# A decayed-key path on eight cores: two scratch reads made in place, one cast moved from GpSimd to ScalarE

## The chip, the cores and the metric

One Trainium2 chip, all 8 cores, one launch. Each core computes its own slice of the sequence and no core talks to another. The metric is the device time of the slowest core, in microseconds (us).

## What is computed

The input x is 2 sequences of 16384 tokens with 1024 features. A gated linear attention block and a channel-mixing block each sit between layer norms, with a residual around each. The part that the change touches is the first one:

```python
q = jax.nn.silu(x @ Wq.T)
f = jax.nn.sigmoid(x @ Wk.T)
log_f = jax.nn.log_sigmoid(f)
k = 1.0 - f
v = x @ Wv.T
...
def step(S, inp):
    q_t, k_t, v_t, g_t = inp
    S = jnp.exp(g_t)[..., :, None] * S + k_t[..., :, None] * v_t[..., None, :]
    o_t = jnp.einsum('bhk,bhkv->bhv', q_t, S)
    return (S, o_t)
...
x = x + _layernorm(_L0_attn_ref(_layernorm(x, axis=-1), ...), axis=-1)
x = x + _layernorm(_L0_ffn_ref(_layernorm(x, axis=-1), ...), axis=-1)
```

There are 8 heads of 128 features each. The scan over tokens keeps a 128x128 state for each head, in which each key feature decays by its own gate.

## The kernel before, in words

Each core takes 4096 tokens and 256 warm-up tokens ahead of them, so 4352 tokens: 17 tiles of 256 (`TILE`). Features lie on partitions and tokens on the free axis. All large matmuls are three bf16 products of a split operand (a high part `_h` and the remainder `_l`).

There are two stages. Stage A (up to about 2640 us) computes projections and attention and writes the attention output to DRAM. Stage B reads it back, projects it and does the channel mixing. The change is in stage A alone.

A tile has two chunks of 128 tokens (`CH`): an even one and an odd one. For each chunk:

- `a_prep` makes the decayed queries and keys. VectorE runs 8 scans, one for each head (L331), that sum the log gates into `b_sb`. ScalarE takes `ebq` = exp(b+44) (L335) and `ebk` = exp(-b-44) (L338). VectorE multiplies the query by `ebq` into `tmp` (L341), casts it to `qt_h` (L345) and subtracts for `qt_l` (L347). GpSimd multiplies the key by `ebk` into the same `tmp` (L351), ScalarE casts that to `kt_h` (L355), and GpSimd subtracts for `kt_l` (L358). ScalarE then takes 8 exponentials of the chunk's remaining decay into `ebq` (L363, one a head), and GpSimd multiplies the key by that into `tmp` (L368), casts it to `kx_h` (L371) and subtracts for `kx_l` (L373). `kx` is what the next chunk needs of this one.
- `a_vproj` projects the values of the chunk on TensorE (L401), and VectorE moves them out of PSUM in four pieces of 512 columns (L409, L411, L413, L416).
- `a_gla` forms the 128x128 score blocks of each head within the chunk (L447) and, against the chunk before, with `kx` (L480). VectorE masks and splits the scores (L458, L461, L463) and scales and splits those of the chunk before (L492, L495). TensorE multiplies by the values into `p_O` (L515, L532). ScalarE moves the result out (L548).

Every engine runs its instructions in the order in which the program emits them, and waits on semaphores that count finished instructions of each engine. There is no planner. Within a tile's turn the order is: `a_bc` of the new tile, `a_prep` of the even chunk, `a_prep` of the odd chunk, `a_vproj` and `a_gla` of the even chunk, `a_vproj` of the odd one, `a_ln` and `a_wk` of the new tile, `a_gla` of the odd chunk, `a_wq` and `a_stats`. So on VectorE both chunks' scans and query work stand ahead of the first value move and the first score split.

`tmp` is one buffer. The names `qt_fh` and `kt_fh` both stand for it, and the `kx` product is put there too. `b_sb`, `ebq` and `ebk` are also single. Waits that keep these apart:

- The first scan of a chunk waits until ScalarE has finished everything emitted for it so far, the exponentials L363 of the chunk before in the same tile among them (they read `b_sb`).
- L351 waits for `ev_qt` (the end of L347), since `tmp` still holds the query until then.
- L363 waits for `ev_qtmul` (the end of L341), which was the last reader of `ebq`, and stands behind L355 on ScalarE.
- L335 of the next chunk waits for `ebq_free`, the end of L368.
- L341 of the next chunk waits for `tmp_free`, the end of L373.

Of the kernel before, what the change touches and what calls it, by code (L numbers as in the profile page):

```python
# [6 lines left out]
F32 = mybir.dt.float32  # L7
# [85 lines left out]
def build_program(tok, warm, debug=False):  # L93
# [164 lines left out]
    for nm in ("wk", "wq", "wv"):  # L258
        wA[nm + "h"] = ctxA.enter_context(nc.sbuf_tensor(nm + "h", [128, NCH, D], BF16))
        wA[nm + "l"] = ctxA.enter_context(nc.sbuf_tensor(nm + "l", [128, NCH, D], BF16))  # L260
    x_sb = ctxA.enter_context(nc.sbuf_tensor("x_sb", [128, NCH, TILE], F32))
    tmp = ctxA.enter_context(nc.sbuf_tensor("tmp", [128, H, CH], F32))
    qt_fh = tmp[:]
    kt_fh = tmp[:]
    ln_h = ctxA.enter_context(nc.sbuf_tensor("ln_h", [128, NCH, TILE], BF16))
    ln_l = ctxA.enter_context(nc.sbuf_tensor("ln_l", [128, NCH, TILE], BF16))
    k_sb = ctxA.enter_context(nc.sbuf_tensor("k_sb", [128, H, TILE], F32))
# [27 lines left out]

    st = {
        "x_free": ("V", 0),
        "tmp_free": ("G", 0),
        "fq_free": [("V", 0), ("V", 0)],
        "k_free": ("G", 0),  # L300
        "g_free": ("V", 0),
# [20 lines left out]
    def a_prep(gc):  # L322
        q, cc = gc // 2, gc % 2
        tsl = slice(cc * CH, (cc + 1) * CH)
        par = gc % 2
        tpar = gc % 3
        fpar = q % 2
        aq = at[q]
        for h in range(H):
            wv = [aq["ev_g"], ("V", C["V"]), ("S", C["S"])] if h == 0 else ()  # L330
            op("vector", lambda e, h=h, tsl=tsl: e.tensor_tensor_scan(  # L331
                b_sb[:, h, :], g_sb[:, h, tsl], g_sb[:, h, tsl], 0.0, ALU.add, ALU.bypass),
               wait=wv, inc=[("V", 1)], nop=True)
        ev_b = ev("V")
        ev_ebq = op("scalar", lambda e: e.activation(out=ebq[:], in_=b_sb[:], func=AF.Exp,  # L335
                                                     bias=b_p44[:, 0:1]),
                    wait=[ev_b, st["ebq_free"], ("S", C["S"])], inc=[("S", 1)])
        ev_ebk = op("scalar", lambda e: e.activation(out=ebk[:], in_=b_sb[:], func=AF.Exp,  # L338
                                                     bias=b_m44[:, 0:1], scale=-1.0),
                    wait=[ev_b, st["ebk_free"]], inc=[("S", 1)])  # L340
        op("vector", lambda e, tsl=tsl, fpar=fpar: e.tensor_tensor(  # L341
            qt_fh, fq_sb[:, fpar, :, tsl], ebq[:], ALU.mult),
           wait=[aq["ev_q"], ev_ebq, st["tmp_free"], ("V", C["V"])], inc=[("V", 1)])
        ev_qtmul = ev("V")
        op("vector", lambda e, par=par: e.tensor_copy(qt_h[:, par], qt_fh),  # L345
           wait=[st["qt_free"][par], ("V", C["V"])], inc=[("V", 1)])
        op("vector", lambda e, par=par: e.tensor_tensor(qt_l[:, par], qt_fh, qt_h[:, par],  # L347
                                                        ALU.subtract),
           wait=[("V", C["V"])], inc=[("V", 1)])
        ev_qt = ev("V")  # L350
        op("gpsimd", lambda e, tsl=tsl: e.tensor_tensor(kt_fh, k_sb[:, :, tsl], ebk[:],  # L351
                                                        ALU.mult),
           wait=[aq["ev_k"], ev_ebk, ev_qt, ("G", C["G"])], inc=[("G", 1)])
        ev_ktmul = ev("G")
        ev_kth = op("scalar", lambda e, par=par: e.activation(  # L355
            out=kt_h[:, par], in_=kt_fh, func=AF.Copy),
            wait=[st["kt_free"][par], ev_ktmul, ("S", C["S"])], inc=[("S", 1)])
        op("gpsimd", lambda e, par=par: e.tensor_tensor(kt_l[:, par], kt_fh, kt_h[:, par],  # L358
                                                        ALU.subtract),
           wait=[ev_kth, ("G", C["G"])], inc=[("G", 1)])  # L360
        ev_kt = ev("G")
        for h in range(H):
            op("scalar", lambda e, h=h: e.activation(  # L363
                out=ebq[:, h, :], in_=b_sb[:, h, :], func=AF.Exp, scale=-1.0,
                bias=b_sb[:, h, CH - 1:CH]),
               wait=[ev_qtmul, ev_b, ("S", C["S"])], inc=[("S", 1)])
        ev_ebx = ev("S")
        ev_kxmul = op("gpsimd", lambda e, tsl=tsl: e.tensor_tensor(  # L368
            qt_fh, k_sb[:, :, tsl], ebq[:], ALU.mult),
           wait=[ev_ebx, ev_kt, ev_qt, ("G", C["G"])], inc=[("G", 1)])  # L370
        op("gpsimd", lambda e, tpar=tpar: e.tensor_copy(kx_h[:, tpar], qt_fh),  # L371
           wait=[st["kx_free"][tpar], ("G", C["G"])], inc=[("G", 1)])
# [12 lines left out]
        prep.setdefault(gc, {}).update(
            dict(ev_b=ev_b, ev_qt=ev_qt, ev_kt=ev_kt, par=par, tpar=tpar))
# [646 lines left out]
```

How the kernel before makes its waits and increments, by code:

```python
        def closure(e, fn=fn, waits=waits, incs=tuple(incs), nop=nop):  # L51
            for sem, v in waits:
                e.wait_ge(sem, v)
            if nop:
                e.engine_nop()
            ins = fn(e)
            for sem, k in incs:
                ins.then_inc(sem, k)
# [11 lines left out]
        def closure(e, waits=waits):  # L70
            for sem, v in waits:
                e.wait_ge(sem, v)
```

## Time and profile before

| what | us |
|---|---|
| median of two runs (lowest, highest) | 6044.57 (5975.21, 6113.92) |
| the profiled execution's own time | 5801.5 |
| its span, slowest core (core 5) | 5800.0 |
| spans of the other cores | 5778.2 to 5795.4 |
| mean granted clock of TensorE, as a share of full speed | 0.791 (core 5), 0.790 to 0.795 (all) |
| TensorE busy, core 5 | 3500.2 (60% of the span) |
| VectorE busy | 1900.8 (33%) |
| ScalarE busy | 1023.0 (18%) |
| GpSimd busy | 550.9 (9%) |

Times inside the profile are microseconds from the span's start on the slowest core. The own time and the span of the profiled execution differ by 1.5 us, which lies around the span. The profile page calls TensorE PE, VectorE DVE, ScalarE ACT, GpSimd POOL and SyncE SP. In a row of a timeline the columns are start, duration, engine, line, operation, output<-inputs, shapes and count, and in brackets the idle time of that engine before the row with what ended it.

### The profile page before, as it was taken

To read this page: it belongs to the slowest core of one execution; us is meant where nothing else is said; L and a number is where in the kernel's file an instruction comes from. 1 tells how busy PE (TensorE), PEld (TensorE's weight loads), DVE (VectorE), ACT (ScalarE), POOL (GpSimd) and SP (SyncE) were. 2 spreads that over 40 slices of the span, in tenths; PEclk is the share of its full clock that TensorE was granted. 3 is DMA by queue.
4 is the path that set the end of the run, shared out by engine and by line. 5 is a ranking of instruction groups with operands and counts; after the bars stand their busy time and mean duration, and the time that the engine had idled before them with its cause. 6 is when DMAs were issued, how large, how long until landed. Compare 5 with 4: busy or idle time off the path is not lost.

```text
span 5800.0 us, 65921 instructions; the slowest of 8 cores (5778.2 to 5800.0 us)
## 1 busy us (share of the span) xinstructions
PE 3500.2 (60%) x26608; PEld 2628.2 (45%) x26608; DVE 1900.8 (33%) x1944; ACT 1023.0 (18%) x1563; POOL 550.9 (9%) x273
## 2 busy tenths in 40 slices
PE   0566666666666666662066666766566675656675
PEld 0344444444444444441044455544445554444554
DVE  1233333333333333333123332333332323333233
ACT  0222222222222222221011011111101111111110
POOL 1111111111111111111300000000000000000000
PEclk9777777777777777775577788877778887777887
DMA  2000000000000000001200000000000000000000
GB/s 81 25 14 15 15 14 15 15 15 15 15 15 15 15 15 15 15 8 47 85 21 15 22 22 12 12 22 22 22 22 22 8 15 22 22 22 22 22 7 9
DMA packets 114736, 121.84 MB, mean 21 GB/s; under 512 B 3683, under 2 KB 107270, under 8 KB 114438
## 3 DMA queue, kind: packets, MB, share of 16 engines
q1 hardware_dynamic: 114438, 117.63, 6.6%
q8 instruction: 216, 3.54, 0.2%
q14 instruction: 82, 0.67, 0.0%
HBM read 83.00 MB, written 34.62 MB: 20 GB/s over the span
## 4 chain that ended last, share of the span: by engine, by line
PE 53%; DVE 25%; ACT 7%; DMA 6%; issue 5%; POOL 3%; DVEq 1%; ACTq 0%; POOLq 0%; SPq 0%
PE p_pj L250 40%; PE p_st L231 4%; PE p_pj L401 4%; DVE b_sb L331 3%; PE p_O L515 1%; PE p_O L532 1%; DMA oB<-o_scr 1%; DMA outT<-x_sb 1%; DVE r_a L207 1%; ACT ebq L363 1%; POOL o_pair L764 1%; DVE p_A L458 1%; PE p_A L480 1%; DVE A_l L463 1%; DVE A_h L461 1%
## 5 line engine op out<-in xcount | busy, mean ns | idle before, releaser
L250 PE MATMUL p_pj<-o_pair,woh 128*128 128x256 bf16 x2176 | 429.7, 304 | 545.3 <-POOL o_pair L764 312.6
L250 PEld LDWEIGHTS p_pj<-o_pair,woh 128*128 128x128 bf16 x2176 | 233.6, 108 | 609.6 <-issue 560.7
L231 PE MATMUL p_st<-x_sb,onesc 128*1 128x256 f32 x544 | 171.5, 486 | 475.6 <-ACT oB L898 272.1
L250 PE MATMUL p_pj<-ln_h,wkh 128*128 128x256 bf16 x1088 | 311.6, 286 | 199.6 <-DVE ln_l L614 199.6
L250 PE MATMUL p_pj<-xk_h,wv2h 128*128 128x256 bf16 x1088 | 313.4, 288 | 119.1 <-DVE xk_l L822 119.1
L250 PE MATMUL p_pj<-o_pair,wol 128*128 128x256 bf16 x1088 | 329.6, 303 | 0.0
L231 PEld LDWEIGHTS p_st<-x_sb,onesc 128*1 128x1 f32 x544 | 53.3, 101 | 592.8 <-issue 561.5
L250 PE MATMUL p_pj<-xk_l,wv2h 128*128 128x256 bf16 x1088 | 313.8, 288 | 0.0
L250 PE MATMUL p_pj<-xr_h,wrh 128*128 128x256 bf16 x1088 | 297.6, 274 | 25.2 <-DVE xk_l L939 25.2
L250 PE MATMUL p_pj<-xk_h,wv2l 128*128 128x256 bf16 x1088 | 312.6, 287 | 0.0
L250 PE MATMUL p_pj<-ln_l,wkh 128*128 128x256 bf16 x1088 | 311.2, 286 | 0.0
L250 PE MATMUL p_pj<-ln_h,wkl 128*128 128x256 bf16 x1088 | 310.5, 285 | 0.0
L250 PE MATMUL p_pj<-ln_h,wqh 128*128 128x256 bf16 x1088 | 307.1, 282 | 2.5 <-ACT fq_sb L649 2.5
L250 PE MATMUL p_pj<-ln_l,wqh 128*128 128x256 bf16 x1088 | 307.6, 283 | 0.0
L250 PE MATMUL p_pj<-ln_h,wql 128*128 128x256 bf16 x1088 | 306.6, 282 | 0.0
L250 PE MATMUL p_pj<-xr_l,wrh 128*128 128x256 bf16 x1088 | 297.5, 273 | 0.0
L250 PE MATMUL p_pj<-xr_h,wrl 128*128 128x256 bf16 x1088 | 297.4, 273 | 0.0
L250 PE MATMUL p_pj<-xk_h,wk2l 128*128 128x256 bf16 x1088 | 296.6, 273 | 0.0
L250 PE MATMUL p_pj<-xk_h,wk2h 128*128 128x256 bf16 x1088 | 296.6, 273 | 0.0
L250 PE MATMUL p_pj<-xk_l,wk2h 128*128 128x256 bf16 x1088 | 296.6, 273 | 0.0
L480 PE MATMUL p_A<-qt_h,kx_h 128*128 128x128 bf16 x264 | 71.5, 280 | 371.1 <-DVE A_l L463 371.1
L762 POOL CAST o_pair<-oB 128x2048 bf16<-128x2048 f32 x17 | 32.1, 1889 | 2504.5 <-DMA oB<-o_scr 2504.5
(176 smaller groups left out, 7892.3 us busy)
## 6 DMA issues: line engine op xcount, KB each, us to landing
x_sb<-xT SPq DMA_DIRECT2D x17, 1024.0 KB, 5.5
o_scr<-o_stage SPq DMA_DIRECT2D x68, 256.0 KB, 2.3
oB<-o_scr SPq DMA_DIRECT2D x17, 1024.0 KB, 5.4
xB<-xT SPq DMA_DIRECT2D x17, 1024.0 KB, 5.4
outT<-x_sb SPq DMA_DIRECT2D x16, 1024.0 KB, 4.7
wstage<-wkT SPq DMA_DIRECT2D x8, 512.0 KB
wstage<-wqT SPq DMA_DIRECT2D x8, 512.0 KB
wstage<-wvT SPq DMA_DIRECT2D x8, 512.0 KB
```

Of the source, the lines that this page charges most:

```text
L207: op("vector", lambda e: e.reciprocal(r_a[:], r_t0[:]), wait=[("S", C["S"])], inc=[("V", 1)], nop=True)
L231: op("tensor", lambda e, ci=ci: e.matmul(p_st[0:1, 0:TILE], onesc[:], x_ap[:, ci, :], start=(ci == 0), stop=(ci == NCH - 1)), wait=wv if c ...
L250: e.matmul(bank[:, 0:TILE], wop[:, ci, dj * 128:(dj + 1) * 128], xop[:, ci, :], start=first, stop=last),
L331: op("vector", lambda e, h=h, tsl=tsl: e.tensor_tensor_scan(b_sb[:, h, :], g_sb[:, h, tsl], g_sb[:, h, tsl], 0.0, ALU.add, ALU.bypass), wa ...
L363: op("scalar", lambda e, h=h: e.activation(out=ebq[:, h, :], in_=b_sb[:, h, :], func=AF.Exp, scale=-1.0, bias=b_sb[:, h, CH - 1:CH]), wait ...
L401: e.matmul(bank[:], lnop[:, ci, tsl], wop[:, ci, half * 512:(half + 1) * 512], start=first, stop=last),
L458: op("vector", lambda e, bank=bank: e.tensor_tensor(bank[:], bank[:], mask4[:], ALU.mult), wait=[ev_Amm[g4], ("V", C["V"])], inc=[("V", 1)])
L461: op("vector", lambda e, bank=bank, Ah=Ah: e.tensor_copy(Ah[:], bank[:]), wait=[("V", C["V"])], inc=[("V", 1)])
L463: op("vector", lambda e, bank=bank, Ah=Ah, Al=Al: e.tensor_tensor(Al[:], bank[:], Ah[:], ALU.subtract), wait=[("V", C["V"])], inc=[("V", 1)])
L480: e.matmul(bank[:, (h - 4 * g4) * 128:(h - 4 * g4 + 1) * 128], kop[:, xpar, h, :], qop[:, h, :], start=first, stop=last),
L515: e.matmul(obank[:, (h - 4 * g4) * 128:(h - 4 * g4 + 1) * 128], vop[:, par, h, :], aop[:, (h - 4 * g4) * 128:(h - 4 * g4 + 1) * 128], star ...
L532: e.matmul(obank[:, (h - 4 * g4) * 128:(h - 4 * g4 + 1) * 128], vop[:, ppar, h, :], axop[:, g4, (h - 4 * g4) * 128:(h - 4 * g4 + 1) * 128] ...
```

## The change

The scratch buffer `tmp` is gone. The query product overwrites `ebq`, the key product overwrites `ebk`, and the `kx` product overwrites `ebq` again. The waits follow: GpSimd's key product no longer waits for the end of the query split (`ev_qt`); ScalarE's eight exponentials wait for `ev_qt` in place of `ev_qtmul`; `ebq` is free for the next chunk at the end of the `kx_l` subtraction, not at the end of the `kx` product; `ebk` is free at the end of the `kt_l` subtraction. `tmp_free` is gone with the buffer. And the cast to `kx_h` is done by ScalarE (an activation with Copy) where GpSimd did it; GpSimd's `kx_l` subtraction waits for it. Nothing of stage B changes. Lines behind L261 move up by 3 or 4.

```diff
-    tmp = ctxA.enter_context(nc.sbuf_tensor("tmp", [128, H, CH], F32))
-    qt_fh = tmp[:]
-    kt_fh = tmp[:]
...
-            qt_fh, fq_sb[:, fpar, :, tsl], ebq[:], ALU.mult),
-           wait=[aq["ev_q"], ev_ebq, st["tmp_free"], ("V", C["V"])], inc=[("V", 1)])
+            ebq[:], fq_sb[:, fpar, :, tsl], ebq[:], ALU.mult),
+           wait=[aq["ev_q"], ev_ebq, ("V", C["V"])], inc=[("V", 1)])
...
-        op("vector", lambda e, par=par: e.tensor_copy(qt_h[:, par], qt_fh),
+        op("vector", lambda e, par=par: e.tensor_copy(qt_h[:, par], ebq[:]),
...
-        op("gpsimd", lambda e, tsl=tsl: e.tensor_tensor(kt_fh, k_sb[:, :, tsl], ebk[:],
+        op("gpsimd", lambda e, tsl=tsl: e.tensor_tensor(ebk[:], k_sb[:, :, tsl], ebk[:],
                                                         ALU.mult),
-           wait=[aq["ev_k"], ev_ebk, ev_qt, ("G", C["G"])], inc=[("G", 1)])
+           wait=[aq["ev_k"], ev_ebk, ("G", C["G"])], inc=[("G", 1)])
...
-               wait=[ev_qtmul, ev_b, ("S", C["S"])], inc=[("S", 1)])
+               wait=[ev_qt, ev_b, ("S", C["S"])], inc=[("S", 1)])
...
-            qt_fh, k_sb[:, :, tsl], ebq[:], ALU.mult),
-           wait=[ev_ebx, ev_kt, ev_qt, ("G", C["G"])], inc=[("G", 1)])
-        op("gpsimd", lambda e, tpar=tpar: e.tensor_copy(kx_h[:, tpar], qt_fh),
-           wait=[st["kx_free"][tpar], ("G", C["G"])], inc=[("G", 1)])
-        op("gpsimd", lambda e, tpar=tpar: e.tensor_tensor(kx_l[:, tpar], qt_fh,
+            ebq[:], k_sb[:, :, tsl], ebq[:], ALU.mult),
+           wait=[ev_ebx, ("G", C["G"])], inc=[("G", 1)])
+        ev_kxh = op("scalar", lambda e, tpar=tpar: e.activation(
+            out=kx_h[:, tpar], in_=ebq[:], func=AF.Copy),
+            wait=[st["kx_free"][tpar], ev_kxmul, ("S", C["S"])], inc=[("S", 1)])
+        op("gpsimd", lambda e, tpar=tpar: e.tensor_tensor(kx_l[:, tpar], ebq[:],
                                                           kx_h[:, tpar], ALU.subtract),
-           wait=[("G", C["G"])], inc=[("G", 1)])
+           wait=[ev_kxh, ("G", C["G"])], inc=[("G", 1)])
         ev_kx = ev("G")
         st["kx_ready"][tpar] = ev_kx
-        st["ebq_free"] = ev_kxmul
-        st["ebk_free"] = ev_ktmul
+        st["ebq_free"] = ev_kx
+        st["ebk_free"] = ev_kt
         st["k_free"] = ("G", C["G"])
-        st["tmp_free"] = ev_kx
```

How the instructions stand on GpSimd in the first chunk of a tile and the start of the second, before, with the semaphores that each waits for (S counts ScalarE's instructions, G GpSimd's, V VectorE's):

```order
L351 TENSOR_TENSOR tmp<-k_sb,ebk 128x1024 [waits G,S,V]
L358 TENSOR_TENSOR kt_l<-tmp,kt_h 128x1024 [waits S,G]
L368 TENSOR_TENSOR tmp<-k_sb,ebq 128x1024 [waits S,G,V]
L371 CAST kx_h<-tmp 128x1024 [waits G]
L373 TENSOR_TENSOR kx_l<-tmp,kx_h 128x1024 [waits G]
L351 TENSOR_TENSOR tmp<-k_sb,ebk 128x1024 [waits G,S,V]
```

The same place on GpSimd after the change:

```order
L347 TENSOR_TENSOR ebk<-k_sb,ebk 128x1024 [waits G,S]
L354 TENSOR_TENSOR kt_l<-ebk,kt_h 128x1024 [waits S,G]
L364 TENSOR_TENSOR ebq<-k_sb,ebq 128x1024 [waits S,G]
L370 TENSOR_TENSOR kx_l<-ebq,kx_h 128x1024 [waits S,G]
L347 TENSOR_TENSOR ebk<-k_sb,ebk 128x1024 [waits G,S]
```

The cast has gone from GpSimd's row, no product waits for VectorE (V) any more, and the last subtraction now waits for ScalarE (S).

ScalarE at the same place before:

```order
L335 ACTIVATE ebq<-b_sb,b_p 128x1024
L338 ACTIVATE ebk<-b_sb,b_m 128x1024
L355 ACTIVATE kt_h<-tmp 128x1024
L363 ACTIVATE ebq<-b_sb 128x128 x8
L335 ACTIVATE ebq<-b_sb,b_p 128x1024
```

And after the change:

```order
L331 ACTIVATE ebq<-b_sb,b_p 128x1024
L334 ACTIVATE ebk<-b_sb,b_m 128x1024
L351 ACTIVATE kt_h<-ebk 128x1024
L359 ACTIVATE ebq<-b_sb 128x128 x8
L367 ACTIVATE kx_h<-ebq 128x1024
L331 ACTIVATE ebq<-b_sb,b_p 128x1024
```

One activation more stands between the eight exponentials and the next chunk's first exponential. The orders of VectorE, TensorE and SyncE are what they were.

## Rows read from the trace of the kernel before

**Rows 1.** Waits of stage A (0 to 2640 us): total us, times, longest

```profile
PE p_A L480 <- DVE A_l L463: 365.7, 64, 18.7
...
PE p_O L515 <- DVE A_l L463: 18.7, 1, 18.7
```

**Rows 2.** TensorE timeline, the same wait in one tile

```profile
1309.20 0.26 PE L480 MATMUL p_A<-qt_h,kx_h 128*128 128x128 bf16 x1 [18.39 <-DVE A_l L463]
```

**Rows 3.** The chain that ended last, same tile: start us, us, what

```profile
1290.88 7.67 DVE b_sb L331 x8
...
1298.73 1.16 ACT ebq L335
1300.12 1.24 DVE tmp L341
```

**Rows 4.** VectorE timeline, same tile

```profile
1273.97 2.84 DVE L331 TENSOR_TENSOR_SCAN b_sb<-g_sb 128x128 f32<-128x128 f32 x8
1279.68 1.22 DVE L341 TENSOR_TENSOR tmp<-fq_sb,ebq 128x1024 f32<-128x1024 f32 x1 [2.87 <-ACT ebq L335]
1281.01 0.69 DVE L345 CAST qt_h<-tmp 128x1024 bf16<-128x1024 f32 x1
1281.81 1.22 DVE L347 TENSOR_TENSOR qt_l<-tmp,qt_h 128x1024 bf16<-128x1024 f32 x1
...
1302.25 1.23 DVE L347 TENSOR_TENSOR qt_l<-tmp,qt_h 128x1024 bf16<-128x1024 f32 x1
1303.58 0.69 DVE L409 CAST vt_h<-p_pj 128x512 bf16<-128x512 f32 x1
```

**Rows 5.** ScalarE timeline, same tile

```profile
1279.35 1.14 ACT L338 ACTIVATE ebk<-b_sb,b_m 128x1024 f32<-128x1024 f32 x1
1285.67 1.06 ACT L355 ACTIVATE kt_h<-tmp 128x1024 bf16<-128x1024 f32 x1 [5.18 <-POOL tmp L351]
1286.82 3.85 ACT L363 ACTIVATE ebq<-b_sb 128x128 f32<-128x128 f32 x8
...
1299.79 1.13 ACT L338 ACTIVATE ebk<-b_sb,b_m 128x1024 f32<-128x1024 f32 x1
...
1315.85 0.60 ACT L548 ACTIVATE o_stage<-p_O 128x512 f32<-128x512 f32 x1 [4.74 <-PE p_O L532]
```

**Rows 6.** GpSimd timeline, same tile

```profile
1283.18 2.35 POOL L351 TENSOR_TENSOR tmp<-k_sb,ebk 128x1024 f32<-128x1024 f32 x1 [57.35 <-DVE qt_l L347]
1286.93 2.12 POOL L358 TENSOR_TENSOR kt_l<-tmp,kt_h 128x1024 bf16<-128x1024 f32 x1 [1.41 <-ACT kt_h L355]
1290.94 2.50 POOL L368 TENSOR_TENSOR tmp<-k_sb,ebq 128x1024 f32<-128x1024 f32 x1 [1.89 <-PE p_A L447]
1293.57 1.04 POOL L371 CAST kx_h<-tmp 128x1024 bf16<-128x1024 f32 x1
1294.75 2.12 POOL L373 TENSOR_TENSOR kx_l<-tmp,kx_h 128x1024 bf16<-128x1024 f32 x1
1303.62 2.34 POOL L351 TENSOR_TENSOR tmp<-k_sb,ebk 128x1024 f32<-128x1024 f32 x1 [6.75 <-DVE qt_l L347]
```

**Rows 7.** VectorE timeline, the first four scans of the odd chunk singly

```profile
1290.88 0.42 DVE L331 TENSOR_TENSOR_SCAN b_sb<-g_sb 128x128 f32<-128x128 f32 x1 [7.85 <-ACT ebq L363]
1291.22 2.49 DVE L331 TENSOR_TENSOR_SCAN b_sb<-g_sb 128x128 f32<-128x128 f32 x1
1293.65 1.24 DVE L331 TENSOR_TENSOR_SCAN b_sb<-g_sb 128x128 f32<-128x128 f32 x1
1294.81 2.33 DVE L331 TENSOR_TENSOR_SCAN b_sb<-g_sb 128x128 f32<-128x128 f32 x1
```

**Rows 8.** Stage B, GpSimd and VectorE beside each other, then L916's durations in ns

```profile
3807.70 4.07 POOL L764 TENSOR_TENSOR o_pair<-oB,o_pair 128x2048 bf16<-128x2048 f32 x1
3811.18 2.74 DVE L916 TENSOR_TENSOR scr<-ln 128x2048 f32<-128x2048 f32 x1
L916 DVE TENSOR_TENSOR scr<-ln x17: 2292/2386/2814, 2971.8 to 5678.5; 128x2048 f32<-128x2048 f32 x17
```

More of the change, by code:

```diff
@@ L297, in build_program @@
         "x_free": ("V", 0),
-        "tmp_free": ("G", 0),
         "fq_free": [("V", 0), ("V", 0)],
@@ L341, in a_prep @@
         op("vector", lambda e, tsl=tsl, fpar=fpar: e.tensor_tensor(
-            qt_fh, fq_sb[:, fpar, :, tsl], ebq[:], ALU.mult),
-           wait=[aq["ev_q"], ev_ebq, st["tmp_free"], ("V", C["V"])], inc=[("V", 1)])
+            ebq[:], fq_sb[:, fpar, :, tsl], ebq[:], ALU.mult),
+           wait=[aq["ev_q"], ev_ebq, ("V", C["V"])], inc=[("V", 1)])
         ev_qtmul = ev("V")
-        op("vector", lambda e, par=par: e.tensor_copy(qt_h[:, par], qt_fh),
+        op("vector", lambda e, par=par: e.tensor_copy(qt_h[:, par], ebq[:]),
            wait=[st["qt_free"][par], ("V", C["V"])], inc=[("V", 1)])
-        op("vector", lambda e, par=par: e.tensor_tensor(qt_l[:, par], qt_fh, qt_h[:, par],
+        op("vector", lambda e, par=par: e.tensor_tensor(qt_l[:, par], ebq[:], qt_h[:, par],
                                                         ALU.subtract),
@@ L350, in a_prep @@
         ev_qt = ev("V")
-        op("gpsimd", lambda e, tsl=tsl: e.tensor_tensor(kt_fh, k_sb[:, :, tsl], ebk[:],
+        op("gpsimd", lambda e, tsl=tsl: e.tensor_tensor(ebk[:], k_sb[:, :, tsl], ebk[:],
                                                         ALU.mult),
-           wait=[aq["ev_k"], ev_ebk, ev_qt, ("G", C["G"])], inc=[("G", 1)])
+           wait=[aq["ev_k"], ev_ebk, ("G", C["G"])], inc=[("G", 1)])
         ev_ktmul = ev("G")
         ev_kth = op("scalar", lambda e, par=par: e.activation(
-            out=kt_h[:, par], in_=kt_fh, func=AF.Copy),
+            out=kt_h[:, par], in_=ebk[:], func=AF.Copy),
             wait=[st["kt_free"][par], ev_ktmul, ("S", C["S"])], inc=[("S", 1)])
-        op("gpsimd", lambda e, par=par: e.tensor_tensor(kt_l[:, par], kt_fh, kt_h[:, par],
+        op("gpsimd", lambda e, par=par: e.tensor_tensor(kt_l[:, par], ebk[:], kt_h[:, par],
                                                         ALU.subtract),
```

## The prediction

> **What bounds the kernel now.** I read the page first: TensorE is the busiest engine at 60% of the span, so the end is set where TensorE waits. Then the waits of stage A: the longest repeated one is TensorE before the first L480 matmuls, for the score split A_l on VectorE [rows 1]. The 64 are two a chunk; the long one is the even chunk's first, 16 times, and in the tile that I follow it is 18.39 us, from 1290.8 to 1309.2 [rows 2]. A 17th of the same kind stands in the first tile, before L515, since that chunk has no predecessor [rows 1]. So I read the chain that ended last through this tile: eight scans of the odd chunk on VectorE, ScalarE's ebq, then the query product, its cast and its subtraction on VectorE, then the value moves and the splits, in order [rows 3, 4]. What moves the end of the odd chunk's L347, at 1302.25 + 1.23 = 1303.48, moves TensorE. GpSimd is on no piece of it by name, but two things tie it in: the odd scans wait for ScalarE's eight exponentials, which stand behind kt_h, which waits for GpSimd's L351; and the scans beside GpSimd are slow.
>
> That slowness is the main reading. The even chunk's eight scans take 2.84 us, with GpSimd idle [rows 4, 6]. The odd chunk's take 7.67 [rows 3]. Taken singly, scan 1 takes 0.42; scan 2 takes 2.49 and ends at 1293.71, 0.27 behind the end of GpSimd's product at 1293.44; scan 3 takes 1.24 and ends 0.28 behind GpSimd's cast; scan 4 takes 2.33 and ends 0.27 behind kx_l [rows 6, 7]. So a scan that comes second does nothing until the GpSimd instruction is over, and one scan slips in between two of them. The other side is there too: the GpSimd product that came while scan 1 ran took 2.50, where the odd chunk's key product, free of this, took 2.34, so it worked from about 1291.10, 0.2 before scan 1's recorded end [rows 6, 7]. In stage B a two-input subtraction on VectorE that overlaps GpSimd's last 0.59 us takes 2.74, against 2.29 at the least [rows 8]. But the value move L409, which reads PSUM, takes its 0.69 with GpSimd's L351 running all the while [rows 4, 6].
>
> **The change, part by part.** I follow the tile in absolute times. It is repeated 17 times.
>
> *Even chunk, key product.* It drops the wait for ev_qt. ebk ends at 1280.49 [rows 5], and GpSimd follows ScalarE 0.20 behind (kt_h ends 1286.73, kt_l starts 1286.93 [rows 5, 6]), so it is issued at 1280.69 instead of 1283.18. The query product runs until 1280.90 and reads two SBUF tensors, as a scan does. By the 0.2 above GpSimd starts to work at 1280.70 and ends at 1283.05 (2.35), 2.48 earlier than before.
>
> *Even chunk, query cast and subtraction.* These now come second. How the cast fares beside GpSimd, the trace doesn't show: no L345 runs beside it. Bounds: 0, as with the PSUM cast L409, or the full hold, as with the scans. I take the full hold, since L345 does 1024 columns in 0.69 and L409 512 in 0.69 [rows 4]: the SBUF cast runs at twice the pace, so it reads or writes over more paths than L409 does, and a second path is what the scans seem to lose to GpSimd. Released at 1283.05, it ends 0.69 - 0.14 later (the scan ends 0.28 behind the release, alone it takes 0.42), at 1283.60. The subtraction follows 0.10 behind: 1283.70 to 1284.93, against 1283.03 before: 1.90 later.
>
> The Trainium skill ("SBUF — State Buffer", section "Who interferes with whom") says that VectorE and GpSimd share one pair of SBUF ports as an exclusive lock for a whole instruction, and that a VectorE instruction takes it with two SBUF inputs or, as a cast can, in a two-port mode. The rows on the scans agree (2.49, 1.24 and 2.33 against 0.42); for the cast no run here shows it. By its rule the sum is the one below; were the cast left free, the first rival.
>
> *Even chunk, exponentials.* kt_h runs 0.14 behind the key product (1285.53 to 1285.67 before): 1283.19 to 1284.25. The eight exponentials now wait for ev_qt: 1284.93 + 0.20 = 1285.13, where they started at 1286.82 [rows 5]. Gain 1.69. kt_l, issued at 1284.45, gets in when the subtraction lets go (1284.73) and ends at 1286.85, before 1289.05, which nobody needs: TensorE's L447 scores are split only after 1306.
>
> *Odd chunk, scans.* They start 1.69 earlier, at 1289.19, with the kx product beside them to 1291.75. Then the moved cast: ScalarE has it from 1291.89 to 1292.95 (1.06, the price of kt_h [rows 5]) and is idle there. GpSimd, which took 1.04 for it, stands empty, and scans 3 to 6 run free (0.345 apart, 2.84 for eight). kx_l is issued at 1293.15, holds the pair from 1293.22 to 1295.34; scan 7 ends at 1295.62 and scan 8 at 1295.97. Before: 1298.55. One hold of the cast (0.9) is gone: 2.56 earlier in all.
>
> *Odd chunk, ebq.* It now waits for kx_l's end (1295.34, seen at 1295.54), but also for the scans (1296.17): the new wait is hidden by 0.6. Were kx_l to come behind all the scans instead, these would end at 1294.1 and kx_l at about 1296.0, so ebq starts at 1296.2 either way.
>
> *Odd chunk, query work.* All shifted by 2.56: the query product from 1297.56 to 1298.79, ebk ends at 1298.36 (1299.79 + 1.13 before [rows 5]). The key product is issued at 1298.56, works from 1298.59 and ends at 1300.93 (2.34). Before, it stood behind the subtraction and beside the PSUM moves, where it held nobody. Now the cast is held: it ends at 1301.48, and the subtraction runs from 1301.58 to 1302.81. Before: 1303.48. So of 2.56 us, 1.89 go back, and 0.67 are left.
>
> *Behind it.* The value moves and splits read PSUM and run beside GpSimd unhindered, as before; they and TensorE come 0.67 earlier. The odd chunk's kx_h is on ScalarE ahead of the output move L548. The exponentials end at about 1306.9, the kx product at 1309.5, kx_h at 1310.7; L548 comes at 1315.2, after 4.74 us of idle before [rows 5]: hidden. Nothing else waits: kx_l of the odd chunk is needed a tile later. tmp's disappearance costs and gives no time by itself. Stage B and the weight loads are untouched.
>
> **Sum.** 17 x 0.67 = 11 us. On the profiled execution's own time, 5801.5 - 11 = 5790. The two runs had a median of 6044.57, 4.2% above that execution, with 2.3% between them; nothing in the profile says where the changed kernel falls in that spread, so I carry the ratio: 5790 / 5801.5 = 0.998, and 6044.57 x 0.998 = 6033. A difference under 2%, 121 us, is about what a measurement of this kernel can't tell from none.
>
> **The rivals.**
>
> *The cast is not held* (0.20). Even: the cast ends at 1281.70, the subtraction waits for 1283.05 and ends at 1284.14; the exponentials start behind kt_h at 1284.35, 2.47 earlier than before; the scans end 3.34 earlier. Odd: key product to 1300.15, subtraction done at 1301.24, 2.24 earlier than 1303.48. 17 x 2.24 = 38: own time 5763, by ratio 6005. For it: L409 beside L351. Against it: the pace of L345.
>
> *Nothing of the query work is held* (0.07), so that GpSimd alone gives way: 3.34 x 17 = 57, own time 5745, by ratio 5985. Against it: the scans and L916 [rows 7, 8].
>
> *GpSimd's kt_l gets in ahead of the query subtraction* (0.07): slower. kt_l is issued 1.40 behind the key product's end (0.14 + 1.06 + 0.20), the subtraction 0.65 behind it. If a released cast takes over 1.3 us and not 0.55, kt_l is first and holds the subtraction for its 2.12. Even: the subtraction ends at 1283.05 + 1.40 + 2.12 + 1.09 = 1287.66, the exponentials start at 1287.86, 1.04 later than before; less the 0.87 of the scans, 0.17 later. Odd: the key product ends at 1303.66, kt_l at 1307.18, the subtraction at 1308.27: 4.79 later than before. 17 x 4.79 = 81: own time 5883, by ratio 6129. For it: GpSimd has won each time in the scans. Against it: 0.75 us of margin.
>
> The unlikely largest gain (every term at its best) is 57 us, 1.0%: the change has no way to 2% in stage A unless TensorE's gap of 18.39 closed by 7 us a tile.
>
> **How the numbers follow.** Forecast 0.63, rivals 0.20, 0.07 and 0.07, anything else 0.03. On the own time the cases span 5745 to 5883. By ratio they span 5985 to 6129, but the three known executions of one kernel already span 5801 to 6114, and the changed kernel's median may fall anywhere in it; so the range goes from 5755 (the first rival on the profiled level) to 6115 (the highest run of before). The likeliest case alone, by ratio from the median, holds 6010 to 6060. Faster by over 2%: 0.03; within 2%: 0.93; slower by over 2%: 0.04, for the third rival with a disturbed measurement.
>
> **What would show it.** Right: the even key product starts 0.2 behind ebk and ends near 2.55 us after it; the cast to qt_h lasts about 2.6 us in both chunks instead of 0.69; the exponentials start 1.7 earlier in the tile; the eight odd scans take about 6.8 us, with two long ones; ebq starts behind the scans, not behind kx_l; TensorE's gap before L480 shrinks by well under 1 us, or, measured from L331's first scan of the tile, L480 starts 0.67 earlier. Wrong: casts of 0.69 with a long subtraction (first rival); subtractions held by kt_l for 2 us or more (third); a gap before L480 that changes by over 3 us; any difference in stage B.

## Result and the profile after

The changed kernel takes 0.9939 of the time before, with an interval of [0.9914, 0.9963]: 0.6% faster, so the same by a bound of 2%, but more than the 0.998 that was forecast. The medians are 5977.64 us (35 runs) and 5982.79 us (34 runs); a good part of the runs of either kernel is disturbed on cores of one half of the chip, which the ratio and the spans and stages below leave out, so that eight of the kernels below stand on four of the eight cores or on six (c_after, e1, e13, e14; e5, e10 to e12). The profiled execution took 5773.94 us, 27.6 less than the 5801.5 before, where I had 5790.

The head of the page of the changed kernel, on its slowest core (core 1), with the row of the granted clock in 40 slices, and below it that row of the kernel before:

```profile
span 5772.1 us, 65888 instructions; the slowest of 8 cores (5740.8 to 5772.1 us)
PE 3457.4 (60%) x26608; PEld 2605.9 (45%) x26608; DVE 1914.7 (33%) x1944; ACT 1059.5 (18%) x1597; POOL 529.8 (9%) x239
PEclk9878878888887777885577788877778888778887
```

```profile
PEclk9777777777777777775577788877778887777887
```

TensorE does the same 26608 matmuls in 3457 us, 43 less than before. VectorE is busy 14 us longer (the held casts) and GpSimd 21 us less (it has one cast a chunk less). The mean clock is 0.800 to 0.805, where it was 0.790 to 0.795.

The waits of stage A (0 to 2640 us; total us, times, longest), which answer to [rows 1]:

```profile
PE p_A L476 <- DVE A_l L459: 403.5, 64, 21.8
PE p_O L511 <- DVE A_l L459: 20.0, 1, 20.0
DVE b_sb L327 <- ACT kx_h L367: 136.1, 17, 8.3
```

TensorE's wait that I called the bound is longer, not shorter: 403.5 against 365.7 us. And VectorE's odd scans wait for a new releaser, the moved cast. One tile shows both. Its rows of VectorE, of ScalarE and of GpSimd, in the tile whose first scan is at 1273.50, stand in place of [rows 4], [rows 5] and [rows 6]:

```profile
1273.50 2.84 DVE L327 TENSOR_TENSOR_SCAN b_sb<-g_sb 128x128 f32<-128x128 f32 x8
1279.14 1.23 DVE L337 TENSOR_TENSOR ebq<-fq_sb,ebq 128x1024 f32<-128x1024 f32 x1 [2.80 <-ACT ebq L331]
1280.47 2.65 DVE L341 CAST qt_h<-ebq 128x1024 bf16<-128x1024 f32 x1
1283.23 1.23 DVE L343 TENSOR_TENSOR qt_l<-ebq,qt_h 128x1024 bf16<-128x1024 f32 x1
1292.41 4.69 DVE L327 TENSOR_TENSOR_SCAN b_sb<-g_sb 128x128 f32<-128x128 f32 x8 [7.96 <-ACT kx_h L367]
1298.62 1.22 DVE L337 TENSOR_TENSOR ebq<-fq_sb,ebq 128x1024 f32<-128x1024 f32 x1 [1.52 <-ACT ebq L331]
1299.95 2.65 DVE L341 CAST qt_h<-ebq 128x1024 bf16<-128x1024 f32 x1
1302.70 1.23 DVE L343 TENSOR_TENSOR qt_l<-ebq,qt_h 128x1024 bf16<-128x1024 f32 x1
```

```profile
1284.60 3.86 ACT L359 ACTIVATE ebq<-b_sb 128x128 f32<-128x128 f32 x8 [0.83 <-DVE qt_l L343]
1291.15 1.06 ACT L367 ACTIVATE kx_h<-ebq 128x1024 bf16<-128x1024 f32 x1 [2.69 <-POOL ebq L364]
```

```profile
1280.16 2.42 POOL L347 TENSOR_TENSOR ebk<-k_sb,ebk 128x1024 f32<-128x1024 f32 x1 [57.47 <-ACT ebk L334]
1283.98 2.46 POOL L354 TENSOR_TENSOR kt_l<-ebk,kt_h 128x1024 bf16<-128x1024 f32 x1 [1.41 <-ACT kt_h L351]
1288.66 2.34 POOL L364 TENSOR_TENSOR ebq<-k_sb,ebq 128x1024 f32<-128x1024 f32 x1 [2.23 <-ACT ebq L359]
1292.41 2.34 POOL L370 TENSOR_TENSOR kx_l<-ebq,kx_h 128x1024 bf16<-128x1024 f32 x1 [1.41 <-ACT kx_h L367]
```

The same tile in us from its first scan, which makes the two kernels and my forecast comparable:

| event in the tile | before | forecast | after |
|---|---|---|---|
| even key product on GpSimd starts | 9.21 | 6.72 | 6.66 |
| even query cast, duration | 0.69 | 2.6 | 2.65 |
| even qt_l ends | 9.06 | 10.96 | 10.96 |
| eight exponentials start | 12.85 | 11.16 | 11.10 |
| odd scans start | 16.91 | 15.22 | 18.91 |
| odd scans end | 24.58 | 22.00 | 23.60 |
| odd query cast, duration | 0.69 | 2.6 | 2.65 |
| odd qt_l ends | 29.51 | 28.84 | 30.43 |
| TensorE restarts (L480, now L476) | 35.23 | 34.56 | 36.14 |

```profile
1309.64 0.27 PE L476 MATMUL p_A<-qt_h,kx_h 128*128 128x128 bf16 x1 [20.62 <-DVE A_l L459]
```

So within the tile the change makes the path 0.9 us longer, and by my sum the kernel would be 17 x 0.9 = 15 us slower. It is faster, so another thing than the path of this tile gives the gain. Means over the eight cores: from the first tile's first scan to the last's, 2353.6 us became 2339.2, and 16 tiles of stage B, which I had called untouched, went from 2700.8 to 2683.7. But for the first and last of a stage, most tiles have one of two lengths some 3 us apart, near 146.8 and 150.1 us in stage A, near 167.2 and 170.4 in stage B. Of stage A's tiles 44 of 112 are long before and 9 after, of stage B's 64 of 120 before and 25 after.

What differs between a long and a short tile is the clock. A long tile of stage A before, cut at 19.0, 42.9, 46.3 and 53.2 us from its first scan (the columns are the stretch, its length, the busy time and in brackets the number of instructions of TensorE, its weight loads, VectorE, ScalarE and GpSimd, then TensorE's granted clock as a share of 2.4 GHz, the busy share of the DMA engines and GB/s):

```profile
976.90:995.90 19.00, 15.72 (x76) 7.56 (x76) 8.08 (x13) 7.73 (x12) 6.50 (x3) 0.86 0.00 1
995.90:1019.80 23.90, 5.44 (x48) 4.96 (x48) 18.40 (x24) 7.05 (x12) 13.30 (x8) 0.50 0.00 0
1019.80:1023.20 3.40, 2.45 (x23) 2.26 (x24) 0.00 (x0) 0.63 (x1) 0.27 (x1) 0.50 0.26 77
1023.20:1030.10 6.90, 5.01 (x21) 2.20 (x20) 1.23 (x2) 2.91 (x4) 0.00 (x0) 0.50 0.14 42
```

The same cuts in the changed kernel's tile ahead of the one shown:

```profile
1126.75:1145.75 19.00, 15.50 (x76) 7.58 (x76) 8.03 (x12) 8.80 (x13) 7.02 (x4) 0.86 0.00 1
1145.75:1169.65 23.90, 5.44 (x48) 4.96 (x48) 19.04 (x25) 7.61 (x13) 11.58 (x5) 0.50 0.00 0
1169.65:1173.00 3.35, 1.83 (x28) 1.57 (x28) 0.00 (x0) 1.12 (x2) 0.00 (x0) 1.00 0.27 78
1173.00:1179.90 6.90, 5.01 (x26) 2.40 (x27) 1.23 (x2) 2.91 (x4) 0.00 (x0) 1.00 0.14 40
```

In both, TensorE stands from some 16 us into the tile until its restart, and the clock is at 1.2 GHz (0.50) from 19 us on. Before, it stays there until 46 or, as here, 53 us in nearly all tiles, although TensorE restarts at 35.2. After, it is back at 2.4 GHz at 43 us in 109 of 120 tiles, although TensorE restarts 0.9 us later. In the third row TensorE gets 28 matmuls done in 1.83 us of busy time, against 23 in 2.45. Added up over the whole tile, a long tile of stage A has 68 us of half speed and a short one 62 before, 64 and 59 after. In stage B a long tile has 66.7 us of half speed and a short one 58.7 (before), and 66.5 and 58.2 after: there the kinds of tile are the same in both kernels, only their numbers differ. The clock's return behind the gap is not all of it: the nine long tiles of stage A after the change have it at 43 us, too, and are at half speed more later on.

### The profile page after: what moved, and what is told of

It reads as the page before. It is cut to its first block, busy times and chain, and to the rows that moved or that the text cites. A ratio compares the mean times of both kernels' runs of the same rounds, so it can differ in the third digit from the quotient of the medians.

```text
span 5772.1 us, 65888 instructions; the slowest of 8 cores (5740.8 to 5772.1 us)
## 1 busy us (share of the span) xinstructions
PE 3457.4 (60%) x26608; PEld 2605.9 (45%) x26608; DVE 1914.7 (33%) x1944; ACT 1059.5 (18%) x1597; POOL 529.8 (9%) x239
## 4 chain that ended last, share of the span: by engine, by line
PE 51%; DVE 28%; ACT 7%; DMA 5%; issue 5%; POOL 2%; DVEq 1%; ACTq 0%; SPq 0%; POOLq 0%
PE p_pj L250 38%; PE p_st L231 4%; PE p_pj L397 3%; DVE b_sb L327 2%; DVE qt_h L341 2%; DVE r_a L207 2%; PE p_O L511 1%; PE p_O L528 1%; DMA outT<-x_sb 1%; ACT ebq L359 1%; PE p_bc L216 1%; PE p_A L476 1%; DVE p_A L454 1%; DVE A_l L459 1%; DVE A_h L457 1%
## 5 line engine op out<-in xcount | busy, mean ns | idle before, releaser
L476 PE MATMUL p_A<-qt_h,kx_h 128*128 128x128 bf16 x264 | 71.6, 281 | 408.9 <-DVE A_l L459 408.9
```

What stands on the lines that cost most here:

```text
L476: e.matmul(bank[:, (h - 4 * g4) * 128:(h - 4 * g4 + 1) * 128], kop[:, xpar, h, :], qop[:, h, :], start=first, stop=last),
```

## Experiments

For each kernel I give where TensorE restarts in a stage A tile; the time of 16 tiles of stage A (first value projection to the last); stage B (first high-part cast of `oB` to the end); and the mean span of the cores over all its runs. The stages are read from the one profiled execution of each kernel; among the eight kernels that have the short stage B by their edits (after, c_after, e1, e2, e4, e7 to e9) it spreads from 2866.6 to 2877.5. c_after is the changed kernel once more, on the chip of e5, e10 and e11; its ratio to the kernel before was 0.9956 [0.9911, 1.0001], which by itself isn't clear of 1:

> The changed kernel itself on the chip of this group, as the mark for the others: mean span of the four cores of an undisturbed die 5750 to 5765 us, stage A (first to last scan) 2339, stage B (16 tiles) 2673 to 2690, xk_l (L935) ending about 26.7 us in a stage B tile.

| kernel | restart | stage A | stage B | mean span |
|---|---|---|---|---|
| before | 35.24 | 2350.8 | 2893.6 | 5787 to 5791 |
| after | 36.14 | 2336.3 | 2875.9 | 5759.6 |
| c_after, the changed kernel on another chip | 36.17 | 2337.7 | 2874.0 | 5763.5 |
| e1, after + wait of the key product | 35.87 | 2337.2 | 2875.3 | 5753.7 |
| e2, after, scans not behind the cast | 34.46 | 2325.8 | 2872.8 | 5741.9 |
| e3, before + 0.8 us | 36.02 | 2335.7 | 2896.7 | 5775.6 |
| e4, after, cast back on GpSimd | 35.36 | 2356.1 | 2871.3 | 5779.7 |
| e5, before + 1.6 us | 36.82 | 2376.4 | 2892.4 | 5815.3 |
| e7, after + unused `tmp` | 36.14 | 2335.7 | 2866.6 | 5750.7 |
| e8, after, both waits set right | 32.51 | 2287.2 | 2877.5 | 5704.0 |
| e9, e2 + 0.8 us | 35.25 | 2340.1 | 2873.1 | 5758.7 |
| e10, before + 17 tiny memsets at the start | 35.24 | 2348.9 | 2894.1 | 5794.4 |
| e11, after + two tiny copies in stage B | 36.14 | 2336.7 | 2915.4 | 5800.9 |
| e12, before without a tiny copy in stage B | 35.22 | 2348.5 | 2878.2 | 5776.1 |
| e13, before + the cast's move alone | 36.07 | 2340.1 | 2896.2 | 5778.0 |
| e14, after + one wait instruction | 36.28 | 2338.3 | 2896.8 | 5781.1 |
| e15, before - one wait instruction | 35.09 | 2346.1 | 2878.9 | 5769.3 |

### Is it the early key product? (e1)

```diff
-           wait=[aq["ev_k"], ev_ebk, ("G", C["G"])], inc=[("G", 1)])
+           wait=[aq["ev_k"], ev_ebk, ev_qt, ("G", C["G"])], inc=[("G", 1)])
```

> The changed kernel with GpSimd's key product waiting for the end of the query subtraction again. Expected by the rows: cast 0.69 again, eight exponentials end at 16.7 us in the tile, kx_h on ScalarE at 20.5, odd scans start at 20.7 and end at 25.4, L480 at 36.1, the place of the changed kernel. Theory 'clock': same time as the changed kernel, 0.994 of before. Theory 'work' with the early key product as its cause: the gain is lost, ratio 1.000 to 1.003.

The even cast is back at 0.69, and the scans run from 20.59 to 25.27 us of the tile. TensorE restarts at 35.87, 0.63 later than before, and the kernel still has the whole gain in both stages. The early key product, on which I had built most of my sum, is worth nothing on balance: without it the exponentials start 1.7 us later and the odd cast takes 2.0 us less. That the casts are held hangs on it alone: 0.69 without it, 2.65 with it.

### What holds the odd scans? (e2)

```diff
-            wv = [aq["ev_g"], ("V", C["V"]), ("S", C["S"])] if h == 0 else ()
+            wv = [aq["ev_g"], ("V", C["V"]), st["b_free"]] if h == 0 else ()
...
+        st["b_free"] = ev_ebx
```

> The changed kernel with the first scan of a chunk waiting for the eight exponentials of the chunk before alone, no longer for all that ScalarE was given (the kx_h cast). Expected by the rows: odd scans start at 15.2 us in the tile and end near 22.0, L480 at 34.5 (1.6 us earlier than in the changed kernel). Theory 'work': 17 x 1.6 = 27 us faster than the changed kernel, ratio to before 0.989. Theory 'clock': not faster in proportion; L480 0.7 earlier than in the kernel before gives anything from 0.990 to 1.003, in steps of 3.4 us a tile.

The scans need only the eight exponentials (the last readers of `b_sb`), and now wait for these and not for everything that ScalarE has been given. VectorE's rows in the tile that begins at 1267.97:

```profile
1283.13 6.76 DVE L328 TENSOR_TENSOR_SCAN b_sb<-g_sb 128x128 f32<-128x128 f32 x8 [4.21 <-ACT ebq L360]
1292.74 2.65 DVE L342 CAST qt_h<-ebq 128x1024 bf16<-128x1024 f32 x1
1295.49 1.23 DVE L344 TENSOR_TENSOR qt_l<-ebq,qt_h 128x1024 bf16<-128x1024 f32 x1
```

The scans start 15.16 us into the tile and take 6.76, and qt_l ends at 28.75: my forecast for the changed kernel was 15.22, 6.78 and 28.84. So the durations and overlaps of the forecast were right, and the start of the scans was the one thing wrong in the tile.

### Is a delay by itself a gain? (e3, e5, e9)

Before + one repeat of the even chunk's first value move, on VectorE between the query work and the score splits; e5 repeats it twice, e9 adds it once to e2:

```diff
+        for _ in range(1 if cc == 0 else 0):
+            op("vector", lambda e, par=par: e.tensor_copy(vt_h[:, par, 0:4, :], p_pj[0][:]),
+               wait=[("V", C["V"])], inc=[("V", 1)])
```

> The kernel before, with one value move of the even chunk (L409, 0.69 us + 0.10) done twice, so that TensorE's restart at L480 comes 0.8 us later in each tile (36.0 us after the tile's first scan; 35.2 before, 36.1 in the changed kernel) and nothing else changes. Theory 'clock' (the gain comes from where TensorE restarts against the granted clock): the clock is back at full speed near 43 us and not 46.3 in most tiles, tiles of 150 us become rare, stage A is 10 to 20 us shorter, the time is 0.994 of before, as in the changed kernel. Theory 'work' (the gain comes from what the change takes off an engine or out of memory): the delay costs its length, 17 x 0.8 = 14 us, ratio 1.002.

> The kernel before with the value move L409 of the even chunk done three times: TensorE's restart 1.6 us later (36.8 after the first scan; 35.2 before, 36.0 in e3). Theory 'clock': the clock comes back at 43 us as in e3, the 1.6 us are taken up, and stage A is 2335 to 2345 as there; or the restart is past its place, and stage A is 2355 to 2390. Theory 'work': stage A 2353 + 27 = 2380.

> e2 (all edits of the change, the scans waiting for the exponentials alone) with one value move L405 more in the even chunk (0.8 us), so that TensorE restarts at 35.25 us in the tile, the very place of the kernel before, with all the edits in. Theory 'clock': the clock is back at 46 or 53 us in most tiles and the tiles are as long as before, 147.5 us on average; stage A and the stretch to stage B lose the 14 us that e2 had over the changed kernel and more, 25 to 45 us over e2. Theory 'work': 17 x 0.8 = 14 us over e2, tiles 145.3.

One needless 0.79 us instruction a tile on the critical path makes stage A 15 us shorter (2335.7), as short as in the changed kernel, with the clock back at 43 us in 93 of 120 tiles. Five of its six runs took 5781 to 5789 us, beside 5792 at the least for the kernel before on the same chip. Twice the delay costs its full price, 25.6 us for 17 x 1.6 = 27. So the time is no steady function of the delay, and 0.9 us happens to fall well. In e5, too, the clock is back at 43 us in most tiles, and yet 50 of the 64 tiles of the undisturbed half are long, with 65 us of half speed each, more of it late in the tile: an early return behind the gap doesn't make a short tile by itself. e9 shows the limit of this reading: with TensorE's restart at 35.25, the kernel before's own place, it takes 14.3 us more than e2, the price of its move, yet 10.7 less than the kernel before. The restart's place alone doesn't decide; what else does, I haven't found.

### Which part of the change gives what? (e4, e13)

e4 is the changed kernel with the cast to kx_h on GpSimd again; e13 is the kernel before with that cast on ScalarE, and with nothing else of the change:

```diff
-        op("gpsimd", lambda e, tpar=tpar: e.tensor_copy(kx_h[:, tpar], qt_fh),
-           wait=[st["kx_free"][tpar], ("G", C["G"])], inc=[("G", 1)])
+        ev_kxh = op("scalar", lambda e, tpar=tpar: e.activation(
+            out=kx_h[:, tpar], in_=qt_fh, func=AF.Copy),
+            wait=[st["kx_free"][tpar], ev_kxmul, ("S", C["S"])], inc=[("S", 1)])
```

> The changed kernel with the kx_h cast back on GpSimd (the in-place products and the early key product kept). Expected by the rows: odd scans from 15.15 to 22.8 us in the tile (they lose the cast's hold again but don't wait for it), L476 at 35.35, within 0.1 of the kernel before. Theory 'clock': tiles 147.5, clock back at 46 or 53, stage A 2353 as before: the whole gain of stage A hangs on the cast's move, because that delays the scans. Theory 'work' (the in-place products bring the gain): stage A near 2339.

> The kernel before with one part of the change alone: ScalarE casts kx_h (from tmp); the scratch buffer, the waits and the in-place products stay as before. Theory (stage A hangs on the scans that stand behind that cast; stage B on the in-place part): no odd cast of the query is held, so TensorE restarts between 35.3 and 36.5 us in the tile, the clock comes back near 43 us and the 16 tiles of stage A take 2334 to 2342 us (before 2350.8); stage B stays at 2890 to 2897. Rival (stage B hangs on what the cast's move does to the instruction streams): stage B 2866 to 2877. Rival (stage A needs both parts): stage A 2348 to 2356.

The two halves of the gain part cleanly. Without the cast's move the scans wait for the exponentials and begin as early as in e2, but three GpSimd instructions run beside them:

```profile
1286.62 7.65 DVE L327 TENSOR_TENSOR_SCAN b_sb<-g_sb 128x128 f32<-128x128 f32 x8 [4.21 <-ACT ebq L359]
```

TensorE restarts at 35.36, as before, and stage A has none of the gain (2356.1), while stage B has all of it (2871.3). The cast's move alone has it the other way round: stage A 2340.1, stage B 2896.2. So stage A's gain is the cast's, stage B's is the in-place part's.

### What in the in-place part reaches stage B? (e7, e14, e15)

e7 allocates `tmp` again without using it. e14 is the changed kernel, in which L337 waits in addition for the end of kx_l, which is always past by then. e15 is the kernel before, in which L341 drops its wait for `tmp_free`; so that this is safe, `ebq` is free only at the end of kx_l:

```diff
-           wait=[aq["ev_q"], ev_ebq, st["tmp_free"], ("V", C["V"])], inc=[("V", 1)])
+           wait=[aq["ev_q"], ev_ebq, ("V", C["V"])], inc=[("V", 1)])
...
-        st["ebq_free"] = ev_kxmul
+        st["ebq_free"] = ev_kx
```

> The changed kernel with the buffer tmp still allocated at its old place and not used, so that all SBUF addresses are those of before. Theory 'clock': as the changed kernel, ratio 0.994. Theory 'work' with the addresses as its cause: 1.000 or above, and stage B back at 2701 us for 16 tiles, not 2684.

> The changed kernel; the query product L341 keeps a wait for the end of kx_l, which is always over by then, so only one wait instruction more stands in VectorE's stream, as in the kernel before. Theory (stage B's 17 us hang on where VectorE's instructions stand, that is on the dropped wait): stage B goes back to 2890 to 2897, stage A stays at 2334 to 2342. Rival (not on VectorE's stream, or on nothing that small): stage B stays at 2866 to 2877.

> The kernel before; the query product L341 drops its wait for tmp_free, which is covered by making ebq free only at the end of kx_l. No computation moves. Theory (the dropped wait of VectorE's stream sets stage B): stage B 2866 to 2877, stage A unchanged at 2348 to 2356. Rival: stage B 2890 to 2897.

The memory isn't where the gain is from: with `tmp` kept, stage B stays short (2866.6, the shortest of all, with no long tile; why it is 9 us below the changed kernel is open). The wait does. Each wait is an instruction of its own in VectorE's stream, once in each chunk of stage A but the first, so 33 times. Put it back, and stage B takes 2896.8; take it from the kernel before, and it takes 2878.9. No computation changes its place in the order in either, and TensorE's restart in stage A moves by 0.15 us. What it shifts is seen in the groups of VectorE's instructions in stage B (2900 to 5640 us; the last number is the idle time ahead of the 16 instructions). The kernel before, core 5:

```profile
L937 DVE CAST xk_h<-scr 128x2048 bf16<-128x2048 f32 x16 | 19.6, 1227 | 8.0 <-DVE scr L935 7.9
```

The changed kernel, and below it e14:

```profile
L933 DVE CAST xk_h<-scr 128x2048 bf16<-128x2048 f32 x16 | 19.6, 1226 | 2.7 <-DVE scr L931 2.6
```

```profile
L933 DVE CAST xk_h<-scr 128x2048 bf16<-128x2048 f32 x16 | 19.6, 1227 | 8.0 <-DVE scr L931 7.9
```

And e15:

```profile
L937 DVE CAST xk_h<-scr 128x2048 bf16<-128x2048 f32 x16 | 19.6, 1226 | 2.7 <-DVE scr L935 2.6
```

Ahead of this cast VectorE stands 0.50 us in the kernel before and in e14, and 0.17 in the changed kernel and in e15. The cast and the xk_l behind it release ScalarE's L771 in each tile of stage B, and that releases TensorE. xk_l ends, counted from the tile's small copy (L906), at 27.12 and 27.05 us in the first two and at 26.72 and 26.71 in the other two. Over the 15 kernels that have this copy (1560 tiles, without each core's first), the tile's length goes with that: of the tiles whose xk_l ends before 26.45 us 2 of 236 are long, up to 26.75 78 of 668, up to 27.15 210 of 406, and behind that 241 of 250. So 0.35 us less of waiting makes about every third tile 3 us shorter. One kernel doesn't fit: in e5 xk_l ends at 26.66 on average, as in the changed kernel, and yet 28 of 60 tiles are long and stage B takes 2892.4. The end of xk_l is not all that decides.

Why one instruction in stage A moves a stand of 0.35 us in stage B, the traces show in part. In the kernel before, a DMA transfer of instructions (8192 bytes, on the queue that the profile calls q14) starts 0.6 us behind the start of the cast. The DMA view of the kernel before at the cast of 3827.96, from 3827 to 3830 us, and that of the changed kernel at the cast of 3810.47, from 3809.5 to 3812.5 us:

```profile
q14 instruction: 1, 0.01, 1.1%
```

```profile
DMA packets 0, 0.00 MB, mean 0 GB/s; under 512 B 0, under 2 KB 0, under 8 KB 0
```

Over the eight cores and 16 tiles each, such a transfer lies within 1.3 us of the cast 128 times of 128 in the kernel before, 128 times in e13 and 126 times in e14, 8 times in e11, and never in the other kernels; those have the stand at 0.17. With its waits counted, VectorE has 128 records from one such cast to the next in all these kernels but e11 (132) and e12 (126), so what lies at the cast in one tile lies there in all. With 33 records fewer ahead of it the transfer comes in 128 tiles of the changed kernel and of e15 at the first r_sb (L828, L832 in e15), where VectorE stands 5.4 us for TensorE in any case. So the stand goes with the place in the stream at which VectorE's instructions are loaded. The transfer starts after the stand and isn't what ends it; what VectorE does in these 0.35 us, no row shows.

### Does stage B answer to small work, too? (e10, e11, e12)

```diff
+    for _ in range(17):
+        op("vector", lambda e: e.memset(eps6[:], EPS_RMS),
+           wait=[("V", C["V"])], inc=[("V", 1)])
```

> The kernel before with 17 tiny memsets on VectorE ahead of everything (under 3 us, beside the weight loads), which only move VectorE's later instructions along its stream. In the kernel before VectorE stands 0.35 us longer than elsewhere ahead of its cast L937 in 16 of 17 stage B tiles. Theory 'stream' (that stand comes of where the instruction lies in the stream): it is gone or elsewhere, xk_l ends 0.35 earlier (26.8 after the tile's copy and not 27.1), 170 us tiles fall from 64 to about 30 of 120, stage B from 2701 to about 2690, stage A stays 2353. Rival (the stand or the tile length comes of the change in stage A): stage B stays 2701.

```diff
+        for _ in range(2):
+            op("vector", lambda e: e.tensor_copy(r_a[:, 0:32], r_a[:, 0:32]),
+               wait=[("V", C["V"])], inc=[("V", 1)])
```

> The changed kernel with two tiny copies on VectorE (about 0.4 us together) ahead of L921 in each stage B tile. Theory 'clock' for stage B (a tile is 167 or 170.6 us long by where TensorE restarts behind xk_l): xk_l ends at 27.1, the 170 us tiles rise from 25 to some 60 to 80 of 120, stage B from 2684 to 2701 or more, that is up to 17 x 3.4 = 58 us for 7 us of work. Rival (VectorE's path counts by its length): 16 x 0.4 = 6 us, stage B 2690, with all tiles 0.4 longer. Stage A 2339 by both.

```diff
-        op("vector", lambda e: e.tensor_copy(ln2[:, :, 0:1], ln2[:, :, TILE:TILE + 1]),
-           wait=[("V", C["V"]), ev_ln2init], inc=[("V", 1)])
```

> The kernel before without VectorE's copy L906 of the last column of the tile before into the first of this one (it leaves that token shift at zero, so the mixing of each tile's first token differs), which makes VectorE's path to xk_l in stage B 0.28 us shorter. Theory 'clock' for stage B: TensorE restarts 0.28 earlier, more tiles of 167.3 and fewer of 170.6: stage B 2701 falls to 2680 to 2690, several times 16 x 0.28 = 4.5 us. Rival (length counts): 2696. Stage A 2353.

e10 is a miss for the time, and a hit for the stand: 17 tiny instructions and their waits at the start of the program take the stand ahead of the cast away (0.17). But GpSimd's cast of `oB` comes 0.4 us later and the subtraction L916 is held longer by GpSimd (2.9 us instead of 2.6 on average), so xk_l ends at 27.17 and stage B is unchanged. Here the end of xk_l, not the stand, goes with the time. e11 and e12 are clear in stage B: some 7 us of work cost 39.5 us, and 4.8 us less work bring 15.4, both in steps of about 3 us a tile. e12 leaves out the token shift of each tile's first token; its ratio to the kernel before, 1.0009 [0.9947, 1.0072], is too wide to show the 15 us.

### Setting the waits right (e8)

e2, and the key product of the odd chunk alone waits for `ev_qt` again, since only there does a held cast stand on the critical path:

```diff
+           + ([ev_qt] if cc == 1 else []), inc=[("G", 1)])
```

> The changed kernel with the scans waiting for the exponentials alone and, in the odd chunk only, the key product behind the query subtraction again, so that the odd cast isn't held. Expected by the rows: scans 15.15 to 21.9, L343 ends at 26.85, TensorE restarts near 32.6, 2.6 us earlier than before. Theory 'work': 17 x 2.6 = 45 us faster than before, 0.992 for stage A's part alone. Theory 'clock': tiles of 143.4 or 146.8 us and little between; stage A with the stretch to stage B (2718 before, 2703 changed, 2689 in e2) 2640 to 2690.

```profile
1270.44 6.76 DVE L328 TENSOR_TENSOR_SCAN b_sb<-g_sb 128x128 f32<-128x128 f32 x8 [4.21 <-ACT ebq L361]
1280.05 0.69 DVE L342 CAST qt_h<-ebq 128x1024 bf16<-128x1024 f32 x1
1280.85 1.23 DVE L344 TENSOR_TENSOR qt_l<-ebq,qt_h 128x1024 bf16<-128x1024 f32 x1
1287.79 0.27 PE L479 MATMUL p_A<-qt_h,kx_h 128*128 128x128 bf16 x1 [16.99 <-DVE A_l L462]
```

TensorE waits 16.99 us instead of 18.39 [rows 2] or 20.62, and restarts 2.7 us earlier in the tile than before. The kernel takes 0.9866 [0.9844, 0.9889] of the time before, and beats both kernels. Against e2 the odd chunk's late key product is worth 1.95 us of path a tile. Stage A gives 63.6 us for 17 x 2.7 = 46 us of path; its tiles last 143.4 us, one such step of 3 us less, which fits the clock but doesn't prove it.

## Why the prediction was wrong

*The clock was no term of the sum.* This is the larger miss, a term put at nothing without a reason. I multiplied the path saved in a tile by 17. The wait before L480 [rows 2] was read as idle time only, though the page's row of the granted clock stood at 0.7 through stage A. With TensorE's gap comes a stretch at 1.2 GHz which outlasts it by 8 to 18 us, and its end moves in steps. 0.8 us more path made stage A 15 us shorter (e3), 1.6 us more made it 26 us longer (e5).

*"They start 1.69 earlier", the odd scans.* This step failed: they start 2.00 later. Their wait is for everything that ScalarE has been given, which I had written down myself for the kernel before. I moved the cast to ScalarE, found it "idle there", and did not ask who counts ScalarE's instructions. The scans now stand behind kx product, cast and all (18.91 = 17.65 + 1.06 + 0.20). The 3.7 us that this costs against the forecast are in part paid back: only kx_l is still beside them, 4.69 us instead of 6.78. The sum of the tile is +0.92 instead of -0.67. e2 takes this one wait away, and the tile then goes as forecast. That the kernel got faster all the same, as forecast, was luck: by the path alone it had to get slower.

*"Stage B and the weight loads are untouched."* Wrong by 17.7 us, over half the gain. The changed code isn't there, but one wait instruction a chunk less in VectorE's stream moves a stand of 0.35 us ahead of the cast L937, and stage B is 17 us shorter with it (e14, e15): more of its tiles are the short ones, which have 8 us less of half speed.

*What held.* The even key product starts 0.15 behind ebk. The cast to qt_h, for which the trace of before had no row, is held in full: 2.65 us for 2.6 in both chunks. The Trainium skill's rule ("SBUF — State Buffer", section "Who interferes with whom"), on which the same sum stood, agrees for the cast: 0.69 us alone, 2.65 beside GpSimd's product. The start of the even chunk's exponentials, the end of its qt_l and the moved cast's 1.06 us fall within 0.1 us. The rivals fail: the cast is held (first, second), and kt_l, 2.46 us long, comes behind the subtraction (third). Two slips of the working change nothing: the odd scans end 2.58 earlier by its own times, not 2.56, and the lower bound of 5755 is named after the first rival, which stands at 5763. The range of the time (5755 to 6115) held the median, since the spread of the runs had set it, while the ratio of 0.998 lies outside the measured interval.

## What to carry to other kernels

When an instruction moves to another engine, look for each wait that counts that engine's instructions, not only for the engine's idle time: here the moved cast came to stand ahead of VectorE's scans, and undoing that alone gave 10.5 us in stage A and 18 in the mean span. Where TensorE stands in every tile, read when its clock comes back, and count a change in the path as a range (here from -15 to +26 us for 0.8 or 1.6 us more), since here a change of well under 1 us a tile came out with the other sign. A variant that does each part of a change alone (e4 and e13, e14 and e15) told which part gave the gain of which stage, and the stream of instructions in the trace then told where to look.

## What was unexpected

- Pure delay paid: one added value move of 0.69 us a tile took 15 us off stage A (e3).
- The clock came back from 1.2 to 2.4 GHz at 43, 46 or 53 us of a tile for restarts of TensorE at 35.2 to 36.1 us, and earlier for the later restart.
- Tiles of stage B last 167.2 or 170.4 us and little between, with 58 or 67 us of half speed, which goes with some 0.3 us in the end of xk_l, though not in e5.
- A wait that is always met, 33 times in stage A, changes the idle time ahead of one cast in stage B from 0.17 to 0.50 us, together with the place in VectorE's stream at which its instructions are loaded. What besides the place of the restart sets the clock's return in stage A (e9), and what besides the end of xk_l sets a tile's length in stage B (e5), stays open.
